# A gated recurrent layer with a shared FFN on one core: the first tile by 128 tokens, weights in pieces, normalised tokens moved by DMA, the last tile in token halves

## The chip, the core and the metric

One core of a Trainium2 chip. Its engines run side by side, each with an instruction stream of its own, and wait for each other by semaphores: TensorE (matrix products), VectorE, ScalarE, GpSimd, and SyncE (SP), which issues nearly all DMAs. The metric is the device time of one execution in microseconds. The kernel before took 754.91 us in the median of three runs (754.83 to 755.73).

## The reference

x is 8192 tokens of 512 features, all float32. It is layer-normalised; a minLSTM gate and candidate are made with four 512x256 weights, and a scan runs over all tokens; a second gate with a 512x512 weight multiplies its result; a shared FFN (256 wide, squared ReLU) is added, and x itself:

```
xn  = (x - mean) / sqrt(var + eps)
z   = sigmoid(xn @ [W_zf W_zs] + b);  ht = xn @ [W_hf W_hs] + b
h_t = (1 - z_t) * h_(t-1) + z_t * ht_t          # scan over the tokens
out = x + sigmoid(h @ W_g + b_g) * h + relu(xn @ Ws1)**2 @ Ws2 (+ routed experts)
```

The routed experts count only where a softmax weight is exactly 1; the kernel bounds that with W_r in the last tile (`routing_bound`, `routing_flag`) and skips them otherwise.

## The kernel before

Tokens go in 16 tiles of 512 (`TOK`), features in 4 blocks of 128 (`K`). Features lie on partitions, so that the scan runs along the free dimension. Each float32 operand is split into a high part `hi` in a reduced format (float32r) and the rest `lo`, and each product is three: hi·hi, lo·hi, hi·lo (`three`, L630, the matmul at L637). A tile has 192 products of 128x128 weights by 512 tokens: 8 units of 12 for z and h (in turn, block by block), 2 of 12 for the FFN's first matrix, 4 of 12 for the gate and 4 of 6 for the FFN's second. Their results go to six PSUM banks in turn (`pj`).

The order of every engine is written out by hand in `one_tile` (ScalarE L339, VectorE L463, TensorE L649). Tile 0 and tile 15 are written apart, the others are a loop of two tiles (`tiles`, L173). In a tile, ScalarE makes z and 1-z (L347, L348) from TensorE's z block, VectorE makes z·ht (`zh`, L471) and scans (L484), ScalarE and VectorE make h's hi and lo parts (L380, L460). Meanwhile the next tile is prepared: statistics of its tokens (L391, L401), 1/std on GpSimd (L294), and the normalising.

Two layouts of x come from HBM. `x_tok` has tokens on partitions, for the statistics. `x_q` has groups of 32 tokens and 128-feature quarters on partitions (32 partitions to a quarter), double-buffered; VectorE's 32x32 transposes (`turn_x` L423, `turn_y` L514) turn it into features on partitions. Means and 1/std, made in the layout of `x_tok`, are copied by ScalarE into that of `x_q` by 16 small copies (`spread`, L358), and 16 VectorE instructions of 128x128 normalise (`ln_apply`, L416). Feature j of a partition block is feature 4p+j, so transposes, the add of x (L520) and the weight splits step through memory by 4 elements (`m::K`).

Tile 0 differs: its normalised tokens are turned by TensorE (L725), after 36 filler transposes and before 10 more (`keep_busy`), and by whole 512-token blocks of features. All of wz's and wh's hi parts are made by ScalarE in four instructions of 128x1024 (L319), the lo parts by GpSimd (L298) and VectorE (L556), before the first products. W_s1, W_g and W_s2 are split inside tile 0 by ScalarE and GpSimd, whole. In the last tile gate and FFN products alternate; then VectorE adds, turns and adds x, and SP stores four quarters (L251). SP's order in a middle tile: load `x_tok`, store, load `x_q`.

Of the kernel before, what the change touches and what calls it, by code (L numbers as in the profile page):

```python
# [18 lines left out]
def minlstm_gated_moe_kernel(  # L19
# [46 lines left out]
    with ctx:  # L66
# [19 lines left out]
        x_q = sb("x_q", [P, 2, G, P])  # L86
        xn = sb("xn", [P, G, P])
        xn_tok = xn[:, :, :].rearrange("p (s a) b -> p s (a b)", s=SB)
# [5 lines left out]
        mean_rstd_q = sb("mean_rstd_q", [P, G, 2])  # L94
# [11 lines left out]
        y = sb("y", [P, G, P])  # L106

# [6 lines left out]
        bias = sb("bias", [P, 3 * K])  # L114
        neg_bz = sb("neg_bz", [P, K])
# [16 lines left out]
        x_loaded, xq_loaded = sem("x_loaded"), [sem(f"xq_loaded{i}") for i in range(2)]  # L132
        bias_loaded = sem("bias_loaded")
        W = ["zf", "hf", "zs", "hs", "w1", "g", "w2", "r"]
# [4 lines left out]
        neg_bz_ready = sem("neg_bz_ready")  # L139

        stats_ready, mean_var_ready, var_eps_ready = sem("stats_ready"), sem("mean_var_ready"), sem("var_eps_ready")
        rstd_ready, ln_kept, spread_ready = sem("rstd_ready"), sem("ln_kept"), sem("spread_ready")
# [11 lines left out]

        bound_step, dist_summed, flag_ready = sem("bound_step"), sem("dist_summed"), sem("flag_ready")
# [37 lines left out]
        def xT_turned(t, k):  # L193

            return pj[k + 1][:, :] if isinstance(t, int) and t == 0 else xT[:, k, :]

        def load_rows(eng, dst, w, semaphore):

            eng.dma_start(dst, w.rearrange("(p j) f -> p j f", j=K)).then_inc(semaphore, 16)

        def half(w, w_in, n):

            return in_order(w)[:, :, :, n * P // 2:(n + 1) * P // 2], loaded(w_in)[:, :, :, n * P // 2:(n + 1) * P // 2]

        def in_order(w):
            return w[:, :, :].rearrange("p k (m c) -> p k m c", m=K)

        def loaded(w_in):
            return w_in.rearrange("p k (c m) -> p k m c", m=K)

        def spread(eng, copy, t):

            eng.wait_ge(rstd_ready, t + SB)
            reached(eng, xn_ready, G * t)
            dst = mean_rstd_q[:, :, :].rearrange("p (s i) v -> p i s v", i=NQ)
            for i in range(NQ):
                for q in range(NQ):
                    copy(dst[q * Q:(q + 1) * Q, i, :, :], mean_rstd[i * Q:(i + 1) * Q, :, :]).then_inc(spread_ready, 1)
# [4 lines left out]
        def _(sp):  # L223
            def load_quad(t, parity):
                for q in range(NQ):
                    sp.dma_start(x_q[q * Q:(q + 1) * Q, parity, :, :],
                                 x_quad[q, :, bass.ts(t, G), :]).then_inc(xq_loaded[parity], 16)

            for s in range(SB):
                sp.dma_start(x_tok[:, s, :], x_v[:, s, :]).then_inc(x0_loaded[s], 16)  # L230
            load_rows(sp, wz_in[:, :, 0:DF], w_zf, w_loaded["zf"])
            load_rows(sp, wz_in[:, :, DF:D], w_zs, w_loaded["zs"])
            load_rows(sp, wh_in[:, :, 0:DF], w_hf, w_loaded["hf"])
            load_rows(sp, wh_in[:, :, DF:D], w_hs, w_loaded["hs"])
# [19 lines left out]

            with sp.Fori(0, NT // 2 - 1) as i:
                for parity in range(2):
                    load_tok(2 * i + parity + 2)
                    store(2 * i + parity)
                    load_quad(2 * i + parity + 2, parity)
            store(NT - 2)  # L260
            store(NT - 1)
            sp.wait_ge(flag_ready, 1)
            routed = sp.value_load(flag[0:1, 0:1])
            sp.wait_ge(y_stored, 16 * NQ * NT)
            with sp.If(routed > 0):
                with sp.Fori(0, NT) as t:
                    sp.wait_ge(y_stored, t * 16 + 16 * NQ * NT)
# [47 lines left out]
        def _(act):  # L315
# [479 lines left out]
```

## Time and profile before

| what | value |
|---|---|
| median of three runs | 754.91 us |
| the profiled execution: its own time / its span | 755.72 / 753.8 us |
| TensorE products busy | 730.8 us (97%) |
| VectorE / ScalarE / GpSimd busy | 630.6 (84%) / 297.8 (40%) / 39.7 us (5%) |
| mean granted TensorE clock | 0.988 |
| HBM read / written | 37.77 / 16.78 MB |

The busy time of an engine is a sum over the whole span; what a change at the start or the end is worth is read from the timelines there. A row of a timeline gives the start, the time, and in brackets the idle time before the row with what ended it. The time of a product includes its way through the array; the step from one product's start to the next is its cost in a row of products.

### The profile page before, as it was taken

How to read it: one execution, taken by the hardware profiler on the slowest of the kernel's cores; microseconds unless marked ns; L12 is line 12 of the kernel's file. 1: busy time of each engine (PE TensorE's matmuls, PEld its weight loads, DVE VectorE, ACT ScalarE, POOL GpSimd, SP SyncE). 2: the span in 40 equal slices, each digit the busy share in tenths (PEclk: the TensorE clock that was granted, in tenths of full speed). 3: DMA queues.
4: the chain of work that ended last, by engine and by line, in shares of the span. 5: the costliest groups of instructions: out<-in, count | busy, mean ns of one | idle time of the engine just before them, and what ended most of it. 6: DMA issues, size and time to landing. Idle time of an engine off the chain costs nothing.

```text
span 753.8 us, 9968 instructions
## 1 busy us (share of the span) xinstructions
PE 730.8 (97%) x3136; PEld 586.0 (78%) x3136; DVE 630.6 (84%) x1053; ACT 297.8 (40%) x632; POOL 39.7 (5%) x37
## 2 busy tenths in 40 slices
PE   6989999999999999999999999999999999999993
PEld 5868888888888888888888888888888888888872
DVE  5699798997979889798897979899797998979745
ACT  5652444325343342534425244432535334253230
POOL 6330000000000000000000000000000000000000
PEclk9999999999999999999999999999999999999997
DMA  8800605114060320606024060511506032040202
GB/s 306 197 0 1 168 0 119 51 34 133 0 167 0 94 73 10 157 0 163 4 60 107 0 167 0 117 50 29 138 0 167 0 87 80 7 105 0 57 0 57
DMA packets 79454, 54.73 MB, mean 73 GB/s; under 512 B 3152, under 2 KB 70736, under 8 KB 79312
## 3 DMA queue, kind: packets, MB, share of 16 engines
q1 hardware_dynamic: 79280, 54.55, 27.9%
q8 instruction: 7, 0.11, 0.1%
q0 software_dynamic: 160, 0.01, 0.0%
q14 instruction: 7, 0.06, 0.0%
HBM read 37.77 MB, written 16.78 MB: 72 GB/s over the span
## 4 chain that ended last, share of the span: by engine, by line
PE 94%; DVE 3%; DMA 1%; ACT 1%; issue 0%; SPq 0%; DVEq 0%
PE pj L637 94%; DMA wz_in<-in_L_attn_W_zf_dram 1%; ACT wz_hi L319 1%; DVE xn L416 1%; DVE y L514 0%; DVE y L520 0%; DVE mean_rstd_all L406 0%; DVE wz_lo L556 0%; DVE gate L508 0%; DVE h L484 0%; SPq L230 0%; DVE gate L503 0%; ACT gate L373 0%; DVE h_lo L460 0%; DVE zh L471 0%
## 5 line engine op out<-in xcount | busy, mean ns | idle before, releaser
L347 ACT ACTIVATE z<-pj,bias 128x512 f32<-128x512 f32 x64 | 44.2, 691 | 171.1 <-PE pj L637 170.7
L471 DVE SCALAR_TENSOR_TENSOR zh<-pj,bias,z 128x512 f32<-128x512 f32 x64 | 47.8, 747 | 70.3 <-PE pj L637 58.3
L637 PE MATMUL pj<-xT_hi,wz_hi 128*128 128x512 f32 x256 | 102.0, 398 | 4.3 <-DVE xT_lo L428 4.3
L637 PE MATMUL pj<-h_hi,wg_hi 128*128 128x512 f32 x256 | 101.9, 398 | 3.4 <-DVE h_lo L460 3.4
L637 PE MATMUL pj<-xT_hi,wz_lo 128*128 128x512 f32 x256 | 101.8, 398 | 0.0
L637 PE MATMUL pj<-xT_lo,wz_hi 128*128 128x512 f32 x256 | 101.8, 398 | 0.0
L637 PE MATMUL pj<-h_hi,wg_lo 128*128 128x512 f32 x256 | 101.4, 396 | 0.0
L637 PE MATMUL pj<-h_lo,wg_hi 128*128 128x512 f32 x256 | 101.4, 396 | 0.0
L637 PE MATMUL pj<-xT_hi,wh_hi 128*128 128x512 f32 x256 | 101.0, 394 | 0.0
L637 PE MATMUL pj<-xT_lo,wh_hi 128*128 128x512 f32 x256 | 100.9, 394 | 0.0
L637 PE MATMUL pj<-xT_hi,wh_lo 128*128 128x512 f32 x256 | 100.9, 394 | 0.0
L373 ACT ACTIVATE gate<-pj,bias 128x512 f32<-128x512 f32 x64 | 44.3, 692 | 136.4 <-PE pj L637 136.4
L484 DVE TENSOR_TENSOR_SCAN h<-a,h,zh 128x512 f32<-128x512 f32 x60 | 76.8, 1279 | 1.1
L514 DVE STREAM_TRANSPOSE y<-gate 128x512 f32<-128x512 f32 x64 | 70.2, 1096 | 1.1
L520 DVE TENSOR_TENSOR y<-y,x_q 128x512 f32<-128x512 f32 x64 | 67.2, 1085 | 0.6
L423 DVE STREAM_TRANSPOSE xT<-xn 128x512 f32<-128x512 f32 x60 | 65.6, 1093 | 0.0
L416 DVE TENSOR_SCALAR xn<-x_q,mean_rstd_q 128x128 f32<-128x128 f32 x240 | 63.7, 343 | 0.0
L503 DVE TENSOR_TENSOR gate<-gate,h 128x512 f32<-128x512 f32 x64 | 43.4, 677 | 22.3 <-ACT gate L373 22.2
L637 PEld LDWEIGHTS pj<-xT_hi,wz_hi 128*128 128x128 f32 x256 | 48.4, 189 | 16.5 <-issue 4.5
L637 PEld LDWEIGHTS pj<-h_hi,wg_hi 128*128 128x128 f32 x256 | 48.3, 189 | 16.0 <-DVE h_lo L460 4.0
L358 ACT ACTIVATE mean_rstd_q<-mean_rstd 32x8 f32<-32x8 f32 x240 | 50.2, 209 | 19.7 <-POOL mean_rstd L294 14.1
L637 PEld LDWEIGHTS pj<-xT_lo,wz_hi 128*128 128x128 f32 x256 | 48.5, 189 | 12.0
(81 smaller groups left out, 1216.6 us busy)
## 6 DMA issues: line engine op xcount, KB each, us to landing
x_q<-in_L_attn_x_dram SPq DMA_DIRECT2D x64, 256.0 KB, 4.9
out_dram<-y SPq DMA_DIRECT2D x64, 256.0 KB, 4.4
x_tok<-in_L_attn_x_dram SPq DMA_DIRECT2D x15, 1024.0 KB, 7.5
x_tok<-in_L_attn_x_dram SPq DMA_DIRECT2D x4, 256.0 KB, 3.7
gate<-in_L_attn_W_g_dram SPq DMA_DIRECT2D x1, 1024.0 KB, 9.8
wz_in<-in_L_attn_W_zf_dram SPq DMA_DIRECT2D x1, 512.0 KB, 6.3
wz_in<-in_L_attn_W_zs_dram SPq DMA_DIRECT2D x1, 512.0 KB, 7.1
y<-in_L_attn_W_hf_dram SPq DMA_DIRECT2D x1, 512.0 KB, 8.0
```

The costliest lines, as they stand in the source:

```text
L319: act.activation(hi, full, ACT.Copy).then_inc(w_hi[n], 1)
L347: act.activation(z[:, c % 2, :], u[:, :], ACT.Sigmoid, bias=bias[:, c:c + 1]).then_inc(z_a_ready, 1)
L358: spread(act, lambda out_, in_: act.activation(out_, in_, ACT.Copy), t + 1)
L373: act.activation(gate[:, m, :], pj_bank(GATE[m])[:, :], ACT.Sigmoid, bias=bias[:, 2 * K + m:2 * K + m + 1]).then_inc(gate_ready, 1)
L416: dve.tensor_scalar(xn[:, g, :], x_q[:, parity, g, :], mean_rstd_q[:, g, 0:1], mean_rstd_q[:, g, 1:2], ALU.subtract, ALU.mult).then_inc(xn ...
L423: dve.transpose(xT[:, j, :].rearrange("p (g r) -> p g r", r=Q), xn[:, :, j::K]).then_inc(xT_ready, 1)
L471: dve.scalar_tensor_tensor(zh[:, c % 2, :], pj_bank(Z_H + 2 * c + 1)[:, :], bias[:, K + c:K + c + 1], z[:, c % 2, :], ALU.add, ALU.mult).t ...
L484: dve.tensor_tensor_scan(h[:, c, :], a[:, c % 2, :], zh[:, c % 2, :], 0.0 if first else h[:, c, TOK - 1:TOK], ALU.mult, ALU.add).then_inc( ...
L503: dve.tensor_tensor(gate[:, m, :], gate[:, m, :], h[:, m, :], ALU.mult).then_inc(gated_ready, 1)
L514: dve.transpose(y[:, :, m::K], gate[:, m, :].rearrange("p (g r) -> p g r", r=Q)).then_inc(y_turned, 1)
L520: dve.tensor_tensor(y[:, :, m::K], y[:, :, m::K], x_q[:, parity, :, m::K], ALU.add).then_inc(y_ready, 1)
L637: mm = pe.matmul(dst, st, mv, start=(i == 0 and j == 0), stop=end)
```

## The change

1. *Weights.* wz, wh, W_s1 and W_g are loaded by four DMAs each (of each half), one for 32 partitions, in an order of rows that makes feature blocks contiguous in runs of 32 columns; x's fourth 128 tokens are loaded behind wz. Splits are made by blocks of 128 output columns, hi by ScalarE and lo by VectorE, the first block before the tile and the others in it. GpSimd splits nothing.
2. *First tile.* Statistics, normalising, TensorE's transposes, hi and lo are made for 128 tokens at a time; TensorE has 28 fillers first and 6 behind each group. z and h of block 0 are made for tokens 0 to 255, then for 256 to 511.
3. *Middle tiles.* `x_tok` is normalised in place by four VectorE instructions behind scan 1. 16 DMAs of 64 KB (`move_xn`) bring it into the layout of quarters, `xn_q`; the turns wait for them. ScalarE's 16 copies go; `x_q`, now for the add of x alone, has one buffer. SP's order: store, load `x_q`, move, load `x_tok`. Turns and the add of x work on contiguous runs.
4. *Last tile.* Four gate products, then the second FFN product for token halves in eight banks of their own. VectorE turns gate·h and adds x before these, and then turns and adds each half product; each half is stored when ready, two quarters by SP and two by ScalarE.
5. *Biases* come as rows of 32, are transposed by VectorE and copied by GpSimd.

```diff
         def load_rows(eng, dst, w, semaphore):
-            eng.dma_start(dst, w.rearrange("(p j) f -> p j f", j=K)).then_inc(semaphore, 16)
+            rows = w.rearrange("(q j r) f -> q r j f", q=NQ, j=K)
+            for q in range(NQ):
+                eng.dma_start(dst[q * Q:(q + 1) * Q, :, :], rows[q]).then_inc(semaphore, 16)
...
+            def move_xn(t):
+                sp.wait_ge(xn_ready, SB * t + SB)
+                sp.wait_ge(xT_ready, K * t)
+                xn_by_group = xn_q[:, :, :].rearrange("p (s i) j -> p s i j", i=NQ)
+                for q in range(NQ):
+                    for i in range(NQ):
+                        sp.dma_start(xn_by_group[q * Q:(q + 1) * Q, :, i, :],
+                                     x_tok[i * Q:(i + 1) * Q, :, q * P:(q + 1) * P]).then_inc(xn_moved, 16)
...
+            for s in range(SB - 1):
+                sp.dma_start(x_tok[:, s, :], x_v[:, s, :]).then_inc(x0_loaded[s], 16)
+            load_rows(sp, wz_in[:, :, 0:DF], w_zf, w_loaded["z"])
+            load_rows(sp, wz_in[:, :, DF:D], w_zs, w_loaded["z"])
+            sp.dma_start(x_tok[:, SB - 1, :], x_v[:, SB - 1, :]).then_inc(x0_loaded[SB - 1], 16)
+            load_rows(sp, wh_in[:, :, 0:DF], w_hf, w_loaded["h"])
+            load_rows(sp, wh_in[:, :, DF:D], w_hs, w_loaded["h"])
...
+            with sp.Fori(1, NT - 2) as t:
+                store(t - 1)
+                load_quad(t)
+                move_xn(t + 1)
+                load_tok(t + 2)
...
-            split_hi("zf", *half(wz_hi, wz_in, 0))
...
+            x0T_hi_part(0)
+            x0T_hi_part(1)
+            split_hi("z", 0, loads=2 * NQ)
+            split_hi("h", 0, loads=2 * NQ)
+            x0T_hi_part(2)
+            x0T_hi_part(3)
+            split_hi("z", 1, loads=2 * NQ)
+            split_hi("h", 1, loads=2 * NQ)
...
+            def ln_apply(t):
+                dve.wait_ge(rstd_ready, t + SB)
+                keep_mean_rstd(t)
+                for s in range(SB):
+                    dve.tensor_scalar(x_tok[:, s, :], x_tok[:, s, :], mean_rstd[:, s, 0:1], mean_rstd[:, s, 1:2],
+                                      ALU.subtract, ALU.mult).then_inc(xn_ready, 1)
             def turn_x(t, j):
-                dve.wait_ge(xn_ready, G * t + G)
+                dve.wait_ge(xn_moved, 16 * NQ * NQ * t)
                 reached(dve, xT_lo_ready, K * t - K + j + 1)
                 dve.transpose(xT[:, j, :].rearrange("p (g r) -> p g r", r=Q),
-                              xn[:, :, j::K]).then_inc(xT_ready, 1)
+                              xn_q[:, :, feats(j)]).then_inc(xT_ready, 1)
...
+                        for half in range(2):
+                            tok = slice(half * (TOK // 2), (half + 1) * (TOK // 2))
+                            pe.wait_ge(xT_lo_ready, 2 * half + 2)
+                            for u, n, whi, wlo in ((0, "z", wz_hi, wz_lo), (1, "h", wh_hi, wh_lo)):
+                                pe.wait_ge(w_ready[n], 1)
...
-            keep_busy(36)
+            keep_busy(28)
             for s in range(SB):
-                pe.wait_ge(xn_ready, (s + 1) * G // SB)
+                pe.wait_ge(xn_ready, s + 1)
...
+                mm.then_inc(xT_ready, 1)
+                keep_busy(6)
```

The order in which instructions stand shows three places. `[waits ...]` names the semaphores an instruction waits for.

VectorE ahead of the first tile, before: from the fourth piece of x on; `wz_lo` and `wh_lo` are half weights.

```order
L561 BN_STATS stats<-x_tok 128x6 [waits x0_loaded3]
L563 BN_AGGR mean_rstd<-stats 128x2 [waits stats_ready]
L565 TENSOR_SCALAR var_eps<-mean_rstd 128x1 [waits mean_var_ready]
L568 TENSOR_SCALAR xn<-x_tok,mean_rstd 128x512 [waits rstd_ready] x4
L406 COPY mean_rstd_all<-mean_rstd 128x8
L556 TENSOR_TENSOR wz_lo<-wz_in,wz_hi 128x16x64 [waits w_hi_zs]
L428 TENSOR_TENSOR xT_lo<-pj,xT_hi 128x512 [waits xT_hi_ready] x4
L556 TENSOR_TENSOR wh_lo<-y,wh_hi 128x16x64 [waits w_hi_hs]
L576 TENSOR_SCALAR neg_bz<-bias 128x4 [waits bias_loaded]
```

And now, where `wz_lo` and `wh_lo` are one block of 128 columns:

```order
L503 TENSOR_TENSOR wz_lo<-wz_in,wz_hi 128x4x128 [waits w_hi_z]
L481 BN_STATS stats<-x_tok 128x6 [waits x0_loaded3]
L483 BN_AGGR mean_rstd<-stats 128x2 [waits stats_ready]
L485 TENSOR_SCALAR var_eps<-mean_rstd 128x1 [waits mean_var_ready]
L489 TENSOR_SCALAR xn_q<-x_tok,mean_rstd 128x4x4x32 [waits rstd_ready]
L503 TENSOR_TENSOR wh_lo<-y,wh_hi 128x4x128 [waits w_hi_h]
L489 TENSOR_SCALAR xn_q<-x_tok,mean_rstd 128x4x4x32 [waits rstd_ready]
L696 STREAM_TRANSPOSE bias_cols<-bias_rows 32x64 [waits bias_loaded]
L497 TENSOR_TENSOR xT_lo<-pj,xT_hi 128x4x128 [waits xT_hi_ready] x2
L457 COPY mean_rstd_all<-mean_rstd 128x8
```

The normalising of the last 128 tokens (the second `xn_q` row) moved behind the lo part of wh's first block.

VectorE at the beginning of tile 0, before, blocks 0 and 1 (`zh`, scan, `h_lo`):

```order
L471 SCALAR_TENSOR_TENSOR zh<-pj,bias,z 128x512 [waits products_done,z_a_ready]
L391 BN_STATS stats<-x_tok 128x6 [waits mean_var_ready,x_loaded]
L391 BN_STATS stats<-x_tok 128x6 x3
L484 SCALAR_TENSOR_TENSOR h<-a,zh 128x512 [waits stats_ready,ln_kept,zh_ready,z_a_ready]
L401 BN_AGGR mean_rstd<-stats 128x2 x4
L403 TENSOR_SCALAR var_eps<-mean_rstd 128x4 [waits mean_var_ready]
L471 SCALAR_TENSOR_TENSOR zh<-pj,bias,z 128x512 [waits products_done,z_a_ready]
L460 TENSOR_TENSOR h_lo<-h,h_hi 128x512 [waits h_hi_ready]
L484 SCALAR_TENSOR_TENSOR h<-a,zh 128x512 [waits zh_ready,z_a_ready]
```

And now:

```order
L503 TENSOR_TENSOR wz_lo<-wz_in,wz_hi 128x4x128 [waits w_hi_z]
L557 SCALAR_TENSOR_TENSOR zh<-pj,bias,z 128x512 [waits products_done,z_a_ready]
L442 BN_STATS stats<-x_tok 128x6 [waits mean_var_ready,x_loaded]
L442 BN_STATS stats<-x_tok 128x6 x3
L570 SCALAR_TENSOR_TENSOR h<-a,zh 128x512 [waits ln_kept,stats_ready,xn_ready,zh_ready,z_a_ready]
L452 BN_AGGR mean_rstd<-stats 128x2 x4
L454 TENSOR_SCALAR var_eps<-mean_rstd 128x4 [waits mean_var_ready]
L503 TENSOR_TENSOR wh_lo<-y,wh_hi 128x4x128 [waits w_hi_h]
L503 TENSOR_TENSOR wz_lo<-wz_in,wz_hi 128x4x128 [waits w_hi_z]
L557 SCALAR_TENSOR_TENSOR zh<-pj,bias,z 128x512 [waits products_done,z_a_ready]
L541 TENSOR_TENSOR h_lo<-h,h_hi 128x512 [waits h_hi_ready]
L570 SCALAR_TENSOR_TENSOR h<-a,zh 128x512 [waits zh_ready,z_a_ready]
```

Ahead of block c's `zh` stands wz's next block, and behind its scan (in block 0 also the statistics of the next tile) wh's next block.

VectorE at the end of the last tile, before:

```order
L514 STREAM_TRANSPOSE y<-gate 128x512 [waits sum_ready,y_stored]
L508 TENSOR_TENSOR gate<-pj,gate 128x512 [waits gated_ready,products_done]
L514 STREAM_TRANSPOSE y<-gate 128x512 [waits sum_ready]
L520 TENSOR_TENSOR y<-y,x_q 128x512 [waits y_turned] x2
L503 TENSOR_TENSOR gate<-gate,h 128x512 [waits gate_ready]
L508 TENSOR_TENSOR gate<-pj,gate 128x512 [waits gated_ready,products_done]
L514 STREAM_TRANSPOSE y<-gate 128x512 [waits sum_ready]
L508 TENSOR_TENSOR gate<-pj,gate 128x512 [waits gated_ready,products_done]
L520 TENSOR_TENSOR y<-y,x_q 128x512 [waits y_turned]
L514 STREAM_TRANSPOSE y<-gate 128x512 [waits sum_ready]
L520 TENSOR_TENSOR y<-y,x_q 128x512 [waits y_turned]
```

And now, from gate block 3 to the end of the first token half (the second half repeats its eight rows on the other four banks):

```order
L600 TENSOR_TENSOR gate<-gate,h 128x512 [waits gate_ready]
L644 STREAM_TRANSPOSE y<-gate 128x16x32 [waits gated_ready]
L648 TENSOR_TENSOR y<-y,x_q 128x16x32 [waits y_turned]
L631 STREAM_TRANSPOSE yT_half<-pj 128x256 [waits products_done,plus_x_ready]
L634 TENSOR_TENSOR y<-y,yT_half 128x8x32 [waits out_turned]
L631 STREAM_TRANSPOSE yT_half<-pj 128x256 [waits products_done]
L634 TENSOR_TENSOR y<-y,yT_half 128x8x32 [waits out_turned]
L631 STREAM_TRANSPOSE yT_half<-pj 128x256 [waits products_done]
L634 TENSOR_TENSOR y<-y,yT_half 128x8x32 [waits out_turned]
L631 STREAM_TRANSPOSE yT_half<-pj 128x256 [waits products_done]
L634 TENSOR_TENSOR y<-y,yT_half 128x8x32 [waits out_turned]
```

Turning gate·h and adding x moved ahead of the FFN product, which is now turned by itself.

## Rows read from the trace of the kernel before

**Rows 1.** the chain in order of time: start us, us, what; the long piece.
```profile
52.82 671.66 PE pj L637 x2871
```

**Rows 2.** TensorE's timeline: start us, us, engine line op, out<-in, xcount [idle before <-releaser].
```profile
11.04 1.25 PE L643 MATMUL tp<-ident 128*128 128x128 f32 x10
...
16.61 0.77 PE L637 MATMUL pj<-xT_hi,wz_hi 128*128 128x512 f32 x1 [4.31 <-DVE xT_lo L428]
...
17.17 0.63 PE L637 MATMUL pj<-xT_hi,wz_lo 128*128 128x512 f32 x1
...
21.44 0.63 PE L637 MATMUL pj<-xT_lo,wz_hi 128*128 128x512 f32 x1
...
24.74 0.39 PE L637 MATMUL pj<-xT_hi,wz_hi 128*128 128x512 f32 x1
...
49.03 0.40 PE L637 MATMUL pj<-h_lo,wg_hi 128*128 128x512 f32 x1
...
52.82 0.80 PE L637 MATMUL pj<-h_hi,wg_hi 128*128 128x512 f32 x1 [3.39 <-DVE h_lo L460]
...
55.98 0.47 PE L637 MATMUL pj<-h_hi,wg_lo 128*128 128x512 f32 x1
...
741.29 0.40 PE L637 MATMUL pj<-hidT_lo,w_hi 128*128 128x512 f32 x1
```

**Rows 3.** windows: us, length, busy by engine, granted clock, DMA share, GB/s.
```profile
11.50:12.00 0.50, 0.50 (x7) 0.50 (x6) 0.00 (x0) 0.50 (x1) 0.50 (x1) 1.00 1.10 350
...
17.00:17.50 0.50, 0.50 (x2) 0.40 (x2) 0.50 (x2) 0.50 (x1) 0.50 (x1) 0.50 0.99 418
...
394.00:395.00 1.00, 1.00 (x6) 0.81 (x5) 0.88 (x2) 0.07 (x1) 0.96 (x1) 1.00 0.81 203
```

**Rows 4.** timeline of VectorE and GpSimd in the first tile.
```profile
8.41 1.91 DVE L568 TENSOR_SCALAR xn<-x_tok,mean_rstd 128x512 f32<-128x512 f32 x4
...
25.02 0.75 DVE L471 SCALAR_TENSOR_TENSOR zh<-pj,bias,z 128x512 f32<-128x512 f32 x1 [3.87 <-PE pj L637]
...
29.89 0.17 DVE L403 TENSOR_SCALAR var_eps<-mean_rstd 128x4 f32<-128x4 f32 x1
...
41.54 3.54 POOL L298 TENSOR_TENSOR w_lo<-w_in,w_hi 128x1024 fp32r<-128x1024 f32 x1 [0.89 <-ACT w_hi L319]
...
42.26 2.85 DVE L406 COPY mean_rstd_all<-mean_rstd 128x8 f32<-128x8 f32 x1
```

**Rows 5.** SP's own timeline at the start.
```profile
0.75 1.85 SPq L230 DMA_DIRECT2D x_tok<-in_L_attn_x_dram  x4
...
4.70 1.11 SPq L199 DMA_DIRECT2D y<-in_L_attn_W_hs_dram  x1
```

**Rows 6.** DMA issues of the first 60 us: KB each, us to landing.
```profile
y<-in_L_attn_W_hs_dram SPq DMA_DIRECT2D x1, 512.0 KB, 8.7
```

**Rows 7.** the page's groups: busy us, mean ns | idle before, releaser.
```profile
L373 ACT ACTIVATE gate<-pj,bias 128x512 f32<-128x512 f32 x64 | 44.3, 692 | 136.4 <-PE pj L637 136.4
...
L514 DVE STREAM_TRANSPOSE y<-gate 128x512 f32<-128x512 f32 x64 | 70.2, 1096 | 1.1
...
L503 DVE TENSOR_TENSOR gate<-gate,h 128x512 f32<-128x512 f32 x64 | 43.4, 677 | 22.3 <-ACT gate L373 22.2
```

**Rows 8.** VectorE's timeline in a middle tile, blocks 3 and after.
```profile
405.32 0.75 DVE L471 SCALAR_TENSOR_TENSOR zh<-pj,bias,z 128x512 f32<-128x512 f32 x1 [0.68 <-PE pj L637]
...
407.78 2.12 DVE L416 TENSOR_SCALAR xn<-x_q,mean_rstd_q 128x128 f32<-128x128 f32 x8
```

**Rows 9.** VectorE's timeline in the same tile, scan 1 and the first turn.
```profile
395.38 1.28 DVE L484 TENSOR_TENSOR_SCAN h<-a,h,zh 128x512 f32<-128x512 f32 x1
...
412.15 1.09 DVE L423 STREAM_TRANSPOSE xT<-xn 128x512 f32<-128x512 f32 x1
```

**Rows 10.** timeline of the end, VectorE and SP.
```profile
745.47 1.08 DVE L520 TENSOR_TENSOR y<-y,x_q 128x512 f32<-128x512 f32 x1
...
746.58 3.41 SPq L251 DMA_DIRECT2D out_dram<-y  x4
```

More of the change, by code:

```diff
@@ new lines, in _ @@
+            store(NT - 3)
+            load_quad(NT - 2)
+            move_xn(NT - 1)
+            store(NT - 2)
+            load_quad(NT - 1)
+            for half in range(2):
+                sp.wait_ge(y_ready, K * (NT - 1) + (half + 1) * K)
+                for q in range(2):
+                    g = slice(half * (G // 2), (half + 1) * (G // 2))
+                    sp.dma_start(out_quad[q, :, (NT - 1) * G:NT * G, :][:, g, :],
+                                 y[q * Q:(q + 1) * Q, g, :]).then_inc(y_stored, 16)
@@ L466, in one_tile @@
                 first = isinstance(t, int) and t == 0
+                _, out_index = out_order(last)
                 for c in range(K):
+                    if first and c < 3:
+                        split_lo("z", c + 1)
+                    if first and c == 3:
+                        split_lo_w1(0)
                     dve.wait_ge(z_a_ready, 2 * (K * t + c) + 1)
@@ L531, in one_tile @@
                     hid_lo_part(t, f)
+                if first:
+                    for m in range(K):
+                        split_lo("w2", m)
                 next_x((1,), ())
@@ L653, in one_tile @@
                 for c in range(K):
-                    for kind, (whi, wlo) in enumerate(((wz_hi, wz_lo), (wh_hi, wh_lo))):
+                    for kind, (n, whi, wlo) in enumerate((("z", wz_hi, wz_lo), ("h", wh_hi, wh_lo))):
                         u = 2 * c + kind
+                        if first and c == 0:
+                            continue
                         if u in (0, 2, 4, 5):
@@ L664, in one_tile @@
                         if first:
-                            for half in "fs":
-                                pe.wait_ge(w_ready["zh"[kind] + half], 1)
+                            pe.wait_ge(w_ready[n], c + 1)
                         three(pj_bank(u)[:, :],
@@ L670, in one_tile @@
                               ).then_inc(products_done, 1)
+                    if first and c == 0:
+                        for half in range(2):
+                            tok = slice(half * (TOK // 2), (half + 1) * (TOK // 2))
+                            pe.wait_ge(xT_lo_ready, 2 * half + 2)
+                            for u, n, whi, wlo in ((0, "z", wz_hi, wz_lo), (1, "h", wh_hi, wh_lo)):
+                                pe.wait_ge(w_ready[n], 1)
+                                mm = three(pj_bank(u)[:, tok],
+                                           [(columns(whi, k, 0), columns(wlo, k, 0), xT_hi[:, k, tok], xT_lo[:, k, tok])
+                                            for k in range(K)])
+                                if half:
+                                    mm.then_inc(products_done, 1)
                 for f in range(KF):
```

345 lines of the change are left out of this document (209 added, 136 removed).

## Prediction

> **What bounds the kernel.** I read the page first, then the chain in order of time, then TensorE's own timeline, then VectorE's in the first and last tile. The chain shows one piece of 671.66 us on TensorE [rows 1]. From 55.98, the eighth product after the last stall, to the last product at 741.29 there are 2935 products [rows 2]; less 0.22 us for the small routing product that is 0.2334 us each, so nothing waits there. 16 tiles x 192 products x 0.2334 = 717.0 us cannot shrink by this change. What can: the 16.61 us before the first product, 7.6 us lost in the first tile, and 12.3 us from the last product's end (741.29 + 0.23) to the end of the span.
>
> The 7.6 us: the first 24 products take 24.74 - 16.61 = 8.13 us for 5.60, because until about 21.9 they start every (21.44 - 17.17)/10 = 0.427 us; the granted clock there is 0.50, the 1.2 GHz level [rows 2, 3]: 2.53 lost. From 49.03 + 0.23 to 52.82 TensorE waits for h_lo: 3.56. Then seven products at the low level, 3.16 for 1.63: 1.53 [rows 2].
>
> The wait at 49.26 comes from VectorE running behind. A copy of 128x8 takes 2.85 us at 42.26, beside a GpSimd split from 41.54 to 45.08 [rows 4].
>
> **The start.** All of first tokens, wz and wh (3 MB) still come before anything else. W_hs is issued at 4.70 and lands 8.7 later, at 13.4 [rows 5, 6]. Now x's fourth piece lies behind wz, and wz and wh come in 16 DMAs instead of 4. SP's issues of x's first pieces took 1.85/4 = 0.46 us, so the last wh piece is issued after 20 x 0.46 + 0.75 = 10.0: not later than its bytes can move. I keep 13.4. Behind it stand, in the order of the first place shown with the change: ScalarE's hi of one piece, 0.69 as its 128x512 sigmoid; VectorE's lo, 0.68 as a contiguous 128x512 [rows 7]; the normalising of the fourth 128 tokens, which VectorE has behind that lo, 1.91/4 = 0.48 [rows 4]; four transposes and six fillers, 1.25 as the ten fillers [rows 2]; 0.2 of handovers. 13.4 + 0.69 + 0.68 + 0.48 + 1.25 + 0.2 = 16.7. The groups of 128 tokens gain nothing at the front: three wait ready for wh. Change **+0.1**; ends: issues bind instead of bytes, -1.0, and the slow-pieces rival below, +4.9.
>
> **First products.** z and h of feature block 0 now go in token halves: 48 products of 256 columns for 24 of 512. At the low level half of 0.427 is 0.2135. At the high level 0.2334 = 0.2135 + 0.02; I halve only the first part: 0.127, between 0.117 (half) and 0.2334 (nothing saved). The low level lasted 5.2 us from the first product and 3.2 us after the stall; I take the mean, 4.2: 20 x 0.2135 + 28 x 0.127 = 7.8 for 8.13: **-0.3**; ends -2.0 (none cold) and +2.1 (all cold).
>
> **The rest of the first tile.** GpSimd's splits go, and with them the rows of 2.85 kind. But VectorE now does all lo pieces, and the piece of wh for block c+1 stands at the end of its list for block c (second place shown with the change). TensorE's h product of c+1 waits for it, while only its own z product, 12 x 0.2334 = 2.8, covers. Block 0: zh starts 25.02 - 24.74 = 0.28 after TensorE goes on; zh, four statistics, scan, mean and variance last until 29.89 + 0.17, 5.04 [rows 2, 4]; lo 0.68, handover 0.05: 6.05 - 2.8 = 3.25 us of stall. Block 1: zh, h_lo and scan 407.78 - 405.32 = 2.46 [rows 8], the copy 0.15, four normalisings of x_tok 1.91, lo 0.73, 0.28: 5.53 - 2.8 = 2.73. Block 2: 2.46 + 0.73 + 0.28 - 2.8 = 0.67, and the same before the second W_s1 half: 7.3 in all. The first stall is as long as the old one, so 1.53 for the clock; the second may cost as much or nothing, I take nothing. 8.85 for 5.09 removed: **+3.8**. Ends: +2.3 (no clock loss) and +5.3 (two). Behind that half VectorE has two w_g pieces, hid and h_lo, 4 x 0.68 = 2.7, beside TensorE's second W_s1 product of 2.8: the gate products come just in time.
>
> **The middle tiles.** Normalising in place replaces 16 instructions of 128x128 by 4 of 128x512, ScalarE loses 16 small copies, and transposes and the add of x lose the stride of four elements. All this lies beside a TensorE that never waits there: 0. Instead 16 DMAs of 64 KB move the normalised tokens, and VectorE's turn waits for them. They start after scan 1, at 395.38 + 1.28 + 0.15 + 1.91 = 398.7. With 0.46 per issue they are out at 406.1; from the end of the stores' issues to the end of the span are 753.8 - 749.99 = 3.8, so the last has landed by 409.9, and the first turn stands at 412.15 [rows 5, 9, 10]: 2.2 to spare, **0**. The price if not is a rival. Queued behind the wait on SP is only the next x_tok load, whose statistics come in the next tile.
>
> **The last tile.** Call T the moment when TensorE has issued its last gate product, were all four gate products in front: 741.52 - 24 x 0.2334 = 735.92. Before, VectorE ends at 745.47 + 1.08 = T + 10.63 [rows 10]. Now: gate 3 at T + 0.28 + 0.69; its product with h 0.72; a turn, now contiguous in and out; the add of x. A turn of gate takes 1.10 and a contiguous op of the same size 0.68 [rows 7]. The add of x had the same stride and took 1.08 [rows 10]; I take the stride as the cause and 0.68 + 0.04 for both: T + 3.2. Then eight pairs of turn and add, each dependent, on 256 columns: 0.75 each (two halves of 0.68 and a handover): T + 9.2. TensorE's 48 half products end at T + 48 x 0.127 + 0.2 = T + 6.3, hidden. So -1.4; ends -2.0, and +1.0 if turns stay at 1.10.
> The stores: after VectorE's end come four issues, 3.41, and 3.8. Now the last half has two issues on SP and two on ScalarE, each half as large: 1.2 for 3.41; ends 0.85 and 1.7: -2.2. Together **-3.6**, from -4.6 to -0.7.
>
> **Sum.** 0.1 - 0.3 + 3.8 + 0 - 3.6 = 0. The profiled execution took 755.72 (span 753.8 and 1.92 around it), 0.81 above the median of 754.91; the forecast stands on the median, 754.9. A measurement of this kernel tells 0.2% (1.5 us) from no change.
>
> **Rivals.**
> *Faster: the clock holds.* TensorE has fillers after each group of 128 tokens, and if it enters the first products at 2.4 GHz and stays there over the stalls, 1.7 and 1.5 us go: 751.7. For it: that the stalls are split in four, three of them shorter than the old one. Against: the wait for wh leaves it idle for 2 to 3 us between the third and fourth group, and 3.39 us of idle brought the low level before [rows 2].
> *Slower: weights in pieces of 32 partitions load slower.* At 11.50 the weights moved at 350 GB/s in 128-partition DMAs; the stores and x_q loads of the middle tiles, on 32 partitions, moved at 203 [rows 3]. wz, wh and x's fourth piece are 2.36 MB: 6.7 us at the one, 11.6 at the other. wh lands 4.9 later, and everything behind it: 759.8. Against: x_q has 512-byte runs, wz 1 KB. Its share decides from about 280 GB/s downward, where it costs 1.7 us. The Trainium skill (SBUF — State Buffer, Door 1: The DMA port swizzle) says that partitions 0 to 31 reach eight of the sixteen ports, so that one such transfer gets half the rate. By that rule the pieces would load at half, unless several in flight reach both halves; the 203 against 350 leans its way, but no row separates it from the shorter runs.
> *Much slower: the moves are late in every tile.* If the issue of a move costs what a store's costs, 3.41/4 = 0.85, 16 take 13.6, and the last lands at 416.1, 4.0 after the turn [rows 9, 10]. Over 14 tiles at most 56; VectorE's idle takes part, I take half: 783. The Trainium skill (DMA: Bandwidth & Descriptors, Rules for kernel authors) warns that transfers under 64 KB pay mostly overhead; these are just that size, and no row here has one.
> *It doesn't do what it says at the end.* Turns stay at 1.10: tail -1.2 instead of -3.6: 757.3.
>
> **Chances.** Forecast 0.34, clock holds 0.31, slow pieces 0.20, late moves 0.06, tail without gain 0.09. Range: 749.7 (the faster rival, less 1.0 of the start's and 1.0 of the tail's low end) to 759.8 (slow pieces in full); late moves are left out. Faster: the first rival and the forecast's lower edge, 0.36. Slower: 0.20 + 0.06 + 0.05 of the tail's rival and 0.03 of the forecast's upper edge, 0.34. Same: the rest, 0.30.
>
> **What would show it.** Start: the first 256-column product at 16.7, and ScalarE's first wh piece at 13.4. First tile: three waits of TensorE for wh_lo, 3.2, 2.7 and 0.7 us, no GpSimd split, no VectorE row of 128x8 above 0.3. Middle: TensorE idle for nothing between the first tile and the last; turns of 0.7. Tail: VectorE's last add 9 us after the last gate product. The forecast is wrong if wh lands past 15, if wh_lo is ready before TensorE's z product ends, or if TensorE waits for a turn in the middle.

## The result, and the profile after

The changed kernel takes 746.00 us in the median (744.71 to 747.94, four executions), the kernel before 755.32 beside it: ratio 0.9876, 95% interval 0.9847 to 0.9906. It is 1.2% faster. The forecast was 754.9 with a range from 749.7 to 759.8; the result lies below it.

The profiled execution took 747.94 us, the longest of the four; its span is 746.2 (753.8 before). First the start. ScalarE's timeline, then TensorE's, both of the changed kernel (start us, us, engine line op, out<-in, xcount [idle before <-releaser]):

```profile
17.38 0.63 ACT L347 ACTIVATE wh_hi<-y 128x512 fp32r<-128x512 f32 x1 [5.27 <-DMA y<-in_L_attn_W_hs_dram]
```

```profile
21.30 0.56 PE L760 MATMUL pj<-xT_hi,wz_hi 128*128 128x256 f32 x1
...
28.57 0.40 PE L760 MATMUL pj<-xT_hi,wz_hi 128*128 128x512 f32 x1
...
34.52 0.50 PE L760 MATMUL pj<-xT_hi,wh_hi 128*128 128x512 f32 x1 [3.03 <-DVE wh_lo L503]
...
44.26 0.50 PE L760 MATMUL pj<-xT_hi,wh_hi 128*128 128x512 f32 x1 [2.37 <-DVE wh_lo L503]
...
77.79 0.39 PE L760 MATMUL pj<-xT_hi,wz_hi 128*128 128x512 f32 x1
...
693.05 0.39 PE L760 MATMUL pj<-xT_hi,wz_hi 128*128 128x512 f32 x1
```

wh lands at 17.4 instead of 13.4, and the first product starts at 21.30 instead of 16.61 [rows 2]. The row at 77.79 is the first product of tile 1, the one at 693.05 that of tile 15. In the kernel before these are (TensorE's timeline again):

```profile
69.12 0.39 PE L637 MATMUL pj<-xT_hi,wz_hi 128*128 128x512 f32 x1
...
696.32 0.39 PE L637 MATMUL pj<-xT_hi,wz_hi 128*128 128x512 f32 x1
```

So the time splits in three. Up to tile 1: 77.79 against 69.12, **+8.67**. Tiles 1 to 14: 615.26 against 627.20, **-11.94**. Tile 15 to the end of the span: 53.15 against 57.48, **-4.3**. The sum is -7.6, which is 746.2 - 753.8. The whole gain and more comes out of the middle tiles, for which the prediction had nothing.

The waits of TensorE in the changed kernel (waited for: us in total, times, longest us), complete, show that TensorE waits for nothing after its first tile:

```profile
PE pj L878 <- DVE xn_q L489: 6.8, 2, 4.3
PE pj L760 <- DVE wh_lo L503: 5.9, 3, 3.0
PE tp L766 <- POOL ident L311: 1.5, 1, 1.5
PE pj L760 <- DVE w_lo L509: 0.6, 1, 0.6
```

All lie ahead of the first tile or in it. In the kernel before no wait lay in the middle tiles either, so the gain there is not a wait removed. The chain's long piece [rows 1] reads now:

```profile
58.48 662.20 PE pj L760 x2892
```

That is 662.20/2892 = 0.2290 us a product, where before it was 0.2334. The same from windows of 140 us in the middle, first of the kernel before, then of the changed one (us, length, busy by engine with instructions, granted clock, DMA share, GB/s):

```profile
300.00:440.00 140.00, 140.00 (x602) 112.20 (x601) 122.12 (x211) 55.41 (x124) 4.03 (x4) 1.00 0.29 74
```

```profile
300.00:440.00 140.00, 140.00 (x613) 114.89 (x613) 103.03 (x175) 46.19 (x77) 3.02 (x3) 1.00 0.41 98
```

TensorE is busy all the time at a granted clock of 1.00 (2.4 GHz) in both, yet starts 602 products in one and 613 in the other. A busy share of 100% hides this; the count beside it shows it. From start to start the mean step is 0.23333 us before and 0.22889 after, in every tile from 1 to 14 (627.20 and 615.26 over 14 x 192 products): 14 x 192 x 0.00444 = 11.95 us.

The moves in a middle tile, SP's timeline and then VectorE's:

```profile
401.06 10.29 SPq L244 DMA_DIRECT2D xn_q<-x_tok  x16
413.01 0.39 SPq L249 DMA_DIRECT2D x_tok<-in_L_attn_x_dram  x1
```

```profile
414.32 0.70 DVE L471 STREAM_TRANSPOSE xT<-xn_q 128x512 f32<-128x512 f32 x1
```

The load at 413.01 stands behind a wait for all 16 moves, so they have landed by then, 1.3 us ahead of the first turn.

The last tile, VectorE and then SP:

```profile
730.83 0.71 DVE L644 STREAM_TRANSPOSE y<-gate 128x512 f32<-128x512 f32 x1
...
732.85 0.69 DVE L600 TENSOR_TENSOR gate<-gate,h 128x512 f32<-128x512 f32 x1 [0.58 <-ACT gate L416]
...
735.05 0.45 DVE L631 STREAM_TRANSPOSE yT_half<-pj 128x256 f32<-128x256 f32 x1
735.54 0.42 DVE L634 TENSOR_TENSOR y<-y,yT_half 128x256 f32<-128x256 f32 x1
...
741.28 0.42 DVE L634 TENSOR_TENSOR y<-y,yT_half 128x256 f32<-128x256 f32 x1
```

```profile
741.73 0.81 SPq L287 DMA_DIRECT2D out_dram<-y  x2
```

Turns take 0.71 instead of 1.10 [rows 7], and four issues of 3.41 [rows 10] became two of 0.81 beside ScalarE's.

### The profile page after: what moved, and what is told of

Same layout as the page of the kernel before. It is cut to its first block, busy times and chain, and to the rows that moved or that the text cites. A ratio compares the mean times of both kernels' runs of the same rounds, so it can differ in the third digit from the quotient of the medians.

```text
span 746.2 us, 9938 instructions
## 1 busy us (share of the span) xinstructions
PE 722.7 (97%) x3190; PEld 594.9 (80%) x3190; DVE 533.7 (72%) x901; ACT 241.0 (32%) x403; POOL 23.1 (3%) x38
## 4 chain that ended last, share of the span: by engine, by line
PE 91%; DVE 2%; issue 0%; ACT 0%
PE pj L760 91%; DVE y L634 0%; DVE yT_half L631 0%; DVE x_tok L464 0%; DVE h L570 0%; DVE zh L557 0%; DVE y L644 0%; DVE y L648 0%; DVE gate L600 0%; ACT gate L416 0%; ACT z L382 0%; DVE wh_lo L503 0%; DVE w_lo L509 0%; ACT a L383 0%; PE tp L816 0%
## 5 line engine op out<-in xcount | busy, mean ns | idle before, releaser
L760 PE MATMUL pj<-xT_hi,wh_hi 128*128 128x512 f32 (+1 forms) x260 | 103.2, 397 | 5.9 <-DVE wh_lo L503 5.9
L760 PE MATMUL pj<-xT_lo,wh_hi 128*128 128x512 f32 (+1 forms) x260 | 102.5, 394 | 0.0
L760 PE MATMUL pj<-xT_hi,wz_hi 128*128 128x512 f32 (+1 forms) x260 | 102.2, 393 | 0.0
L760 PE MATMUL pj<-xT_lo,wz_hi 128*128 128x512 f32 (+1 forms) x260 | 101.6, 391 | 0.0
L760 PE MATMUL pj<-xT_hi,wh_lo 128*128 128x512 f32 (+1 forms) x260 | 101.6, 391 | 0.0
L760 PE MATMUL pj<-xT_hi,wz_lo 128*128 128x512 f32 (+1 forms) x260 | 100.6, 387 | 0.0
L760 PEld LDWEIGHTS pj<-xT_hi,wh_hi 128*128 128x128 f32 x260 | 49.9, 192 | 16.8 <-DVE wh_lo L503 6.3
L760 PEld LDWEIGHTS pj<-xT_lo,wh_hi 128*128 128x128 f32 x260 | 49.7, 191 | 11.3
L760 PEld LDWEIGHTS pj<-xT_hi,wh_lo 128*128 128x128 f32 x260 | 49.7, 191 | 10.7
L760 PEld LDWEIGHTS pj<-xT_hi,wz_lo 128*128 128x128 f32 x260 | 49.4, 190 | 10.5
```

Source lines behind the costliest of these rows:

```text
L760: mm = pe.matmul(dst, st, mv, start=(i == 0 and j == 0), stop=end)
```

## Why does a product take less? Three theories

No instruction of TensorE in a middle tile differs. **A**: the tensors lie elsewhere. The change drops mean_rstd_q (128 bytes per partition) and one 8 KB buffer ahead of xT_hi, so all moving operands (xT, h, hidT) sit 8320 bytes lower; the weights stay. Worked out from the list of allocations, the moving operands went from 64 to 192 modulo 256 bytes, and the weights are at 128. **B**: the other engines do less or other work in a middle tile. **C**: the step differs from execution to execution. In all experiments "step" is the mean time from one 512-column product's start to the next.

**Placement alone, in both kernels** (b_shift, a_shift).

```diff
# b_shift: the kernel before
-        mean_rstd_q = sb("mean_rstd_q", [P, G, 2])
...
         hidT_hi, hidT_lo = sb("hidT_hi", ...
+        mean_rstd_q = sb("mean_rstd_q", [P, G, 2])
# a_shift: the changed kernel
+        pad = sb("pad", [P, G, 2])
         mean_rstd_all = sb("mean_rstd_all", [P, NB, 2])
         xT_hi, xT_lo = sb("xT_hi", ...
```

> The kernel before, with one small tensor (mean_rstd_q, 128 bytes per partition) placed behind hidT instead of ahead of xT_hi, so that all moving operands (xT, h, hidT, hi and lo) lie 128 bytes lower; no instruction changes. Open is why the step between two 512-column products fell from 0.2333 to 0.2289 us in all tiles. Theory A (placement of the moving operands): the step falls to 0.2289 and the time to about 755 - 2900 x 0.0044 = 742. Theory B (what the other engines do in a middle tile): step 0.2333, time 755. Theory C (the step is a matter of the single execution): executions of one kernel differ by several us, and the profile may show either step.

> The changed kernel with 128 unused bytes per partition ahead of xT_hi, so that the moving operands have the kernel before's address within 256 bytes; no instruction changes. Theory A (placement): step 0.2333, time about 746 + 13 = 759. Theory B (other engines): step 0.2289, time 746. Theory C (single execution): either, with a spread within the kernel.

Measured: b_shift 742.78 (ratio to before 0.9831, 0.9815 to 0.9847), a_shift 759.50 (1.0048, 1.0032 to 1.0065; before 755.93 beside both). The same windows, of b_shift and of a_shift:

```profile
300.00:440.00 140.00, 140.00 (x614) 114.86 (x613) 121.32 (x207) 59.59 (x141) 3.02 (x3) 1.00 0.33 83
```

```profile
300.00:440.00 140.00, 140.00 (x602) 112.80 (x601) 101.16 (x169) 44.63 (x74) 3.02 (x3) 1.00 0.35 90
```

The old work at the new place has the fast step, with VectorE still busy for 121 us of 140; the new work at the old place has the slow one, with VectorE at 101. That shows A and refutes B. And it turns the verdict on the change around: at the old place it is **slower**, by 3.6 us (0.5%). The first products of tiles 1 and 15 in a_shift, TensorE's timeline:

```profile
76.66 0.39 PE L761 MATMUL pj<-xT_hi,wz_hi 128*128 128x512 f32 x1
...
703.86 0.39 PE L761 MATMUL pj<-xT_hi,wz_hi 128*128 128x512 f32 x1
```

627.20 us between them, as in the kernel before.

**The middle tiles' part alone, at the old place** (m_alone): normalising in place, 16 moves, no copies on ScalarE.

```diff
-                        if c >= 2:
-                            ln_apply(t + 1, 1 - parity, range(...))
+                        if c == 1:
+                            ln_apply(t + 1)
...
+                move_xn(t + 1)
+                load_tok(t + 2)
```

> The kernel before with the middle tile's part alone: tokens normalised in place by four instructions behind scan 1, moved by 16 DMAs, ScalarE's 16 copies gone, SP's order as in the changed kernel; weights, first tile, 4-element strides, last tile and all addresses as before. Theory A (placement): step 0.2333, time 755 (within 1). Theory B (other engines): step 0.2289, time about 755 - 2850 x 0.0044 = 742. The prediction's own view of this part is 755 as well: it only takes work off VectorE and ScalarE, which do not set the end.

Measured: 759.21 (ratio 1.0044, 1.0028 to 1.0061), step 0.2333: nothing gained in the middle, against B again. The 3.3 us lost are in the first tile (tile 1 starts at 72.56 instead of 69.12), where tile 1 is normalised beside GpSimd's splits, which the full change removes. VectorE's timeline of m_alone, then GpSimd's, then TensorE's:

```profile
34.49 5.55 DVE L418 COPY mean_rstd_all<-mean_rstd 128x8 f32<-128x8 f32 x1
39.95 3.19 DVE L425 TENSOR_SCALAR x_tok<-x_tok,mean_rstd 128x512 f32<-128x512 f32 x1
...
56.42 1.08 DVE L432 STREAM_TRANSPOSE xT<-xn 128x512 f32<-128x512 f32 x1 [5.00 <-DMA xn<-x_tok]
```

```profile
33.48 6.53 POOL L312 TENSOR_TENSOR wg_lo<-gate,wg_hi 128x2048 fp32r<-128x2048 f32 x1 [0.60 <-ACT wg_hi L333]
39.96 2.91 POOL L312 TENSOR_TENSOR w_lo<-w_in,w_hi 128x1024 fp32r<-128x1024 f32 x1
```

```profile
58.77 0.76 PE L646 MATMUL pj<-hidT_hi,w_hi 128*128 128x512 f32 x1 [4.14 <-issue]
```

The copy ends with GpSimd's instruction (40.04 and 40.01), the first normalising 0.3 us behind the next one: the sort of row that the prediction had read at 2.85 us [rows 4], twice as long. In the changed kernel's first tile, without these splits, the same copy took 0.15 us and all four normalisings 1.91. So the moves start late, and the turn that stands at 53.29 in the kernel before waits for them until 56.42. hidT_lo stands behind that turn (57.42), and TensorE, idle for 4.14, goes on with hidT's products at 58.77: here a turn did wait for the moves, in one tile.

**Several places in one kernel** (p_moving, p_weights): paddings before single tensors of the kernel before; in p_moving mean_rstd_q also stands behind hidT again.

```diff
# p_moving
...
+        sb("pad0", [P, 16])
         xT_hi, xT_lo = sb("xT_hi", ...
...
+        sb("pad1", [P, 32])
         h_hi, h_lo = sb("h_hi", ...
...
+        sb("pad2", [P, 40])
         hidT_hi, hidT_lo = sb("hidT_hi", ...
...
```

> The kernel before with the weights where they were (byte address 128 modulo 256) and the moving operands at other places modulo 256: xT (hi and lo) at 0, h at 128, hidT at 32. So far moving operands at 64 gave a step of 0.2333 us, at 192 one of 0.2289 (or, in two of six executions of one kernel, 0.2333). The products of each operand show what its place does. Theory A1 (the moving operand's own place matters): xT, h and hidT differ among themselves, one or more below 0.2333. Theory A2 (the distance between moving operand and weight matters; -64 was slow, +64 fast): the distances here are -128, 0 and -96. If a place gave no loss, its step would be 512 columns at full clock, 0.2133. Time 742 if all are fast, 755 if none.

> The kernel before with the moving operands where they were (64 modulo 256) and the weights elsewhere: wz at 128 as before, wh at 192, wg at 0, W_s1 at 64, W_s2 at 96. Theory A1 (only the moving operand's place matters): all steps 0.2333 and 755 us. Theory A2 (the distance matters): wg at a distance of +64 goes at 0.2289, wz at -64 stays at 0.2333, the others may differ; time between 742 and 755.

One execution each: 750.98 and 748.60. In p_moving the mean steps are 0.2322 to 0.2326 for xT, 0.2295 for h, 0.2339 for hidT. In p_weights 0.2295 for W_g, 0.2326 to 0.2329 for wz, wh and W_s2, and 0.2266 for W_s1, the one pair at a common place (320 modulo 512). Its rows in TensorE's timeline, first and last of 24 products of W_s1, then of 12 of wz:

```profile
401.24 0.39 PE L642 MATMUL pj<-xT_hi,w_hi 128*128 128x512 f32 x1
...
406.45 0.39 PE L642 MATMUL pj<-xT_lo,w_hi 128*128 128x512 f32 x1
...
423.28 0.40 PE L642 MATMUL pj<-xT_hi,wz_hi 128*128 128x512 f32 x1
...
425.85 0.39 PE L642 MATMUL pj<-xT_lo,wz_hi 128*128 128x512 f32 x1
```

5.21/23 = 0.2265 at the end of one tile against 2.57/11 = 0.2336 at the beginning of the next, with the same moving operand: what differs is the weight and its place. So A1 (the moving operand's place alone) falls. A2 (where the two lie relative to each other) holds in part: h and W_g, at a common place in p_moving (128 modulo 512), went at 0.2295. That their neighbours lay at other places does not by itself explain it, for so did W_s1's.

**Everything at one common place** (b_same64, b_same0, a_same).

```diff
# b_same64, a_same: 320 modulo 512 for all (a_same: pad_m of 48)
+        sb("pad_w", [P, 48])
         wz_hi, wz_lo = sb("wz_hi", ...
...
+        sb("pad_m", [P, 16])
         xT_hi, xT_lo = sb("xT_hi", ...
```

> The kernel before with two paddings (192 bytes ahead of the weights, 64 ahead of xT_hi), so that all weights and all moving operands lie at 320 modulo 512; no instruction changes. In the run with the weights at several places, W_s1 and xT at one common place (320 modulo 512) went at 0.2266 us, all other pairs at 0.2295 to 0.2329. Theory A2 (what matters is where moving operand and weight lie relative to each other): all products go at 0.2266 and the time is 755.5 - 2900 x 0.0067 = 736. Theory A3 (W_s1 was faster for another reason, its slices 1 KB apart instead of 2 KB): step 0.2289 or 0.2333, time 742 or 755.

> As the kernel before, with all weights and all moving operands at 0 modulo 512 (paddings of 384 and 64 bytes). Theory A2 in its strict form (only the distance matters): same step as with both at 320, 0.2266 if that holds there. Otherwise the common place itself matters: another step.

> The changed kernel as it is, with weights and moving operands at 320 modulo 512 (two paddings of 192 bytes, no instruction changes), to compare with the kernel before at the same place (735.79). Theory A2 (the gain of the change came from the place its tensors happened to get, and its own parts cost 3 to 4 us, as at 64 modulo 256: 759.50 against 755.93): step 0.2267, time 735.8 + 3.5 = 739.3, slower than the kernel before so placed. If the change had a gain of its own in the middle tiles besides the place: below 735.8.

Measured: b_same64 735.79 (ratio 0.9741, 0.9724 to 0.9758), b_same0 734.15 (one execution), a_same 740.58 (0.9809, 0.9785 to 0.9833). The step is 0.2267 in all three, for W_s1 as for the others, so it was not W_s1 itself. The window of b_same64:

```profile
300.00:440.00 140.00, 140.00 (x619) 115.98 (x618) 122.65 (x213) 58.52 (x134) 3.02 (x3) 1.00 0.34 80
```

Two paddings take 20 us off the kernel before, twice what the change seemed to bring. And at this place too the change itself costs: 740.58 against 735.79, 4.8 us (the kernel before took 755.11 and 755.97 beside them). Placed as the changed kernel is, 746.00 stands against b_shift's 742.78, 3.2 us. Three places, three times slower, by 0.4 to 0.7%.

## The change's own cost: the first tile

**Splits earlier** (a_early): the second and third blocks' splits ahead of tile 0.

```diff
...
-                    if first and c < 3:
-                        split_lo("z", c + 1)
+                    if first and c == 0:
+                        for n, m in (("z", 1), ("h", 1), ("z", 2), ("h", 2)):
+                            split_lo(n, m)
+                    if first and c == 2:
+                        split_lo("z", 3)
+                        split_lo("h", 3)
...
-                    if first and c < 3:
-                        split_lo("h", c + 1)
```

> The changed kernel with the splits of the second and third 128-column block of wz and wh (hi on ScalarE, lo on VectorE) put ahead of the first tile's work instead of between its steps. If TensorE's three waits for wh_lo in the first tile (5.9 us in sum) come from the order on VectorE, they go, and the time falls by 5 to 6 us to about 740.5. If they come from the data's late landing or from ScalarE, they stay and the time is 746. Theories A and B both leave the step at 0.2289 here.

Measured: 737.25 in the median, ratio 0.9745 (0.9729 to 0.9761): some 9 us, more than expected. The low clock behind each long stall goes with the stall, about 1.7 us a time. Waits for wh_lo are gone from the list. But two of the six executions took 748.90 and 749.61 us, the others 736.07 to 737.56, and the profile is of one of the two (the ratio is of the other four). There C is seen, inside A, with a granted clock of 1.00 from 300 to 440 as in the other kernels. It does not replace A: the 40 executions at the old place (32 of the kernel before, 4 of a_shift, 4 of m_alone) and the 16 of the other kernels at the new one (the changed kernel, b_shift, a_two, a_best) all lie within 2.5 us of the median of their set, where the other step would put them some 12 away. TensorE's timeline of this execution around its last wait:

```profile
44.92 0.39 PE L764 MATMUL pj<-xT_lo,w_hi 128*128 128x512 f32 x1
...
46.29 0.40 PE L764 MATMUL pj<-xT_lo,w_hi 128*128 128x512 f32 x1
47.25 0.47 PE L764 MATMUL pj<-xT_hi,w_hi 128*128 128x512 f32 x1 [0.56 <-DVE w_lo L511]
47.56 0.40 PE L764 MATMUL pj<-xT_hi,w_lo 128*128 128x512 f32 x1
...
48.72 0.40 PE L764 MATMUL pj<-xT_hi,w_hi 128*128 128x512 f32 x1
```

Ahead of the wait six steps take 1.37, 0.228 each; behind it five take 1.16, and the step stays at 0.2333 up to the last tile (601 products in the window from 300 to 440). At the place 192 against 128 both steps occur, and the wait at 47.25 set the other. That the moment of restart decides is argued from this one row; no run varied it, and the four waits in the changed kernel's first tile, of 0.55 to 3.03 us, left the step at 0.2289.

**Pieces on two queues** (a_two), and **both** (a_best), and both **at the common place** (best_same, paddings as in a_same). In a_best and best_same the second W_s1 lo piece also moves ahead of zh(3); neither run separates its share.

```diff
+            act.wait_ge(x0_loaded[0], 16)
+            load_rows(act, wz_in[:, :, 0:DF], w_zf, w_loaded["z"], (2, 3))
...
-            load_rows(sp, wz_in[:, :, 0:DF], w_zf, w_loaded["z"])
+            load_rows(sp, wz_in[:, :, 0:DF], w_zf, w_loaded["z"], (0, 1))
...
```

> The changed kernel, with half of wz's and wh's pieces (quarters 2 and 3 of the partitions) issued by ScalarE's queue beside SP's, behind the landing of the first 128 tokens. Each piece is as before 32 partitions. Theory D1 (a piece of 32 partitions is slow because the transfers of one moment go to the same partitions): pieces for different partitions run side by side, 1 KB packets take nearer to 50 than 80 ns, wh lands some 4 us earlier than 17.4, the first 256-column product starts at about 17.5 instead of 21.3, and the time falls by 3 to 4 us to about 742.5. Theory D2 (the scattered rows in HBM, or the number of DMAs, make them slow): packets stay at 80 ns, first product at 21, time 746.

> The changed kernel with both: pieces of wz and wh on two queues, and the splits of blocks 1 and 2 ahead of the first tile, those of W_s1 both ahead of zh(3). If both causes are right, the gains add: 746 - 8.7 (splits, measured as 737.25) - 3.5 (queues) = 734 with steps of 0.2289; with D2, 737. Executions that settle at a step of 0.2333 would be at 747.

> The changed kernel with loads on two queues and early splits (733.0 at a step of 0.2289), with weights and moving operands at 320 modulo 512. A2: step 0.2266, 733.0 - 2900 x 0.0023 = 726.5. A3: 733, or 746 if it settles at 0.2333.

Measured: a_two 743.21 (ratio 0.9840, 0.9815 to 0.9864), a_best 733.04 (0.9703, 0.9686 to 0.9721), best_same 727.34 (0.9630, 0.9613 to 0.9648). Windows of the changed kernel, then of a_two, while wh loads:

```profile
10.00:12.00 2.00, 0.10 (x1) 0.00 (x0) 0.69 (x1) 0.60 (x2) 0.00 (x0) 1.00 1.12 217
12.00:14.00 2.00, 0.00 (x0) 0.00 (x0) 1.79 (x5) 0.11 (x1) 0.06 (x1) 1.00 1.14 217
```

```profile
10.00:12.00 2.00, 0.00 (x0) 0.00 (x0) 0.57 (x1) 0.05 (x1) 0.00 (x0) 1.00 1.11 301
12.00:14.00 2.00, 0.00 (x0) 0.00 (x0) 1.35 (x3) 0.58 (x1) 0.00 (x0) 0.75 1.10 343
```

The engines are full in both, at 217 GB/s when pieces of one quarter of the partitions follow each other, and at up to 343 when two quarters load side by side from two queues, in runs of the same 1 KB. D1 holds in kind; that a second queue alone, for the same quarter, would not do it was not tried. In size it is half: the first product starts at 19.24, 2.1 us earlier, not 3.8, since the rate rose only late (270 for 236 GB/s from 4 to 10). The rest of its gain (4.9 us by the profiles, 2.8 by the times) is in the main the clock: its first products took 6.01 us instead of 7.27, and behind the first stall, as long as the changed kernel's, the clock stayed at the 2.4 GHz level. TensorE's timeline of a_two:

```profile
31.20 0.51 PE L765 MATMUL pj<-xT_hi,wh_hi 128*128 128x512 f32 x1 [3.03 <-DVE wh_lo L508]
...
34.08 0.39 PE L765 MATMUL pj<-xT_hi,wz_hi 128*128 128x512 f32 x1
```

These twelve products take 2.88 us; in the changed kernel (34.52 to 38.96) they take 4.44 at a granted clock of 0.61. best_same adds up (726.5 expected) and beats both kernels: 3.7% under the kernel before. Some 20 us of its 28 are the paddings, which the kernel before can have too: against b_same64, at the same place, it gains 8.5 us, 1.1%.

## Why the prediction was wrong, point by point

- **"717.0 us cannot shrink by this change"; the middle tiles 0.** This step failed. The waits were read rightly: no turn was late, no product waits after the first tile. But 3072 x 0.2334 took the step as fixed by the product's shape. It hangs on where the two operands lie in SBUF: 0.2333, 0.2289 or 0.2267 for the same instruction. On balance the gain over the kernel before is this alone: "faster" came, but not by the prediction's faster rival, for the clock did fall, to 0.50 in the first products and to 0.61 behind two stalls. The allocation list was part of the diff, and no term of the sum, no rival, spoke of it. At the old place (a_shift) tiles 1 to 14 take as long as before, 44.80 us each: there the 0 was right.
- **The moves, 0.** Right: VectorE's turns wait for no move. There was less to spare than the 2.2 us predicted: an issue took 10.29/16 = 0.64 us, not 0.46, and 1.3 were left.
- **The start, +0.1.** Wrong; the rival of slow pieces came true, and with it the prediction's own sign of being wrong, wh past 15: +4.7 for its +4.9. Two misses cancel in that: wh came at 17.4 for 18.3, and from there to the first product it took 3.9 us for 3.3. The same start began its first product at 20.43, 20.49 and 22.02 in a_shift, a_early and a_same, so one execution tells it to about 1 us. The rival had 0.20. The 203 against 350 GB/s [rows 3] had pointed to it, and "512-byte runs" was the wrong reason to doubt it: 1 KB runs did 217. The Trainium skill (SBUF — State Buffer, Door 1: The DMA port swizzle) says that 32 partitions reach half the ports; 217/350 = 0.62, not the half, and a_two's rise agree in direction.
- **First products, -0.3.** 28.57 - 21.30 = 7.27 for 8.13: -0.9. The 256-column step at 2.4 GHz was 0.118 (1.30/11 from 27.15 to 28.45), not 0.127, and the low level lasted 3.3 us (21.30 to 24.64), not 4.2.
- **The rest of the first tile, +3.8.** The four stalls, taken as start to start less one product, were 3.20, 2.54, 0.71 and 0.73 for 3.25, 2.73, 0.67 and 0.67. The term that was mis-sized is the clock: the second stall cost as much as the first, some 1.7 us each (twelve products in 4.44 and 4.43 us instead of 2.75), which the prediction had named and set to nothing. From 28.57 to 77.79, less 168 products of 0.2289, 10.8 us are lost for the 8.85 predicted. It is not fixed by the stall: a_two lost nothing behind its first, a_same nothing behind its second (2.85 us for twelve, after 2.05 idle).
- **The last tile, -3.6.** Right in sum, by luck in part. From T (731.93) to the end of the span 14.3 us, before 753.8 - 735.92 = 17.9: -3.6. VectorE ends at T + 9.8 (9.2 predicted: a pair takes 0.82, not 0.75), the stores take 4.5 behind it (5.0): two misses of half a us that cancel.
- **The sum.** At the old place: +7.5 up to tile 1, 0, -3.6: +3.9 by the profiles, +3.6 by the times. The prediction's own terms, with the rival at the start, would have given 759.8; a_shift took 759.50. So close an agreement is luck: in a_shift's profile the start gave +3.8 for +4.9, the first products -1.4 for -0.3 and the rest of the first tile +5.1 for +3.8. The rest is placement.

The Trainium skill (TensorE: Matmul & The Clock Gate, Back-to-back issue gap) puts the isolated gap of products at full clock at N/2.4 + 2.5 ns, 0.2158 us for N = 512, and says that for streams of weight loads and products this over-counts at large N. The steps here, each product with a weight load of its own, are longer: 0.2267 was the least.

## What to carry to other kernels

Read the step from start to start of the bounding engine before taking it as fixed, and count instructions in a window: an engine at 100% busy can still be 3% slower. A change that adds or drops a tensor moves all that are allocated behind it; compare two versions with their operands at the same place before crediting either, and try a few paddings: those here were 64 to 384 bytes per partition. Where weights must come in pieces of 32 partitions, let pieces for different quarters load side by side from two queues.

## What the runs showed of the hardware that was not expected

- 128 bytes of padding change a 512-column float32r product of 128x128 weights from 0.2333 to 0.2289 us, a common place of all operands, 320 or 0 modulo 512 bytes, 0.2267; over 2900 products 13 and 19 us. The one pair at 128 modulo 512 went at 0.2295. What collides, and which other distances are good, is open: only the pairs told above were tried.
- At one place two steps were possible (0.2289 and 0.2333), kept for hundreds of us, changed at a wait of under 1 us.
- A stall of TensorE of 3.03 us was followed by the 1.2 GHz level in the changed kernel (twelve products in 4.44 us) and not in a_two (2.88 us).
- Two VectorE instructions beside GpSimd's splits took 5.55 us (a copy of 128x8) and 3.19 us; without these splits such a copy took 0.15 and four such normalisings 1.91.
